# An audio tower on one core: state 0 in front of the residual, expert sums over three steps, loops written out

## The chip, the core and the metric

One Trainium2 core runs the whole kernel. Its engines: PE multiplies matrices, DVE, ACT and POOL work elementwise, SP issues transfers. Each runs its own program in order and waits on semaphores. The metric is the device time in microseconds from start to end, the median of several runs.

## What is computed

Eight batches of 750 x 256 inputs pass through a tokenizer, a state space mixer and a mixture of eight experts, the latter two with residuals:

```python
h = relu((layernorm(x.reshape(8, 375, 512)) * gamma + beta) @ W.T + b)     # tokens: 8 x 375 x 256
u, delta, B, C = split(layernorm(h) @ W_in.T); u = conv4(u) + conv_b; delta = softplus(delta)
for n in range(32):                                                        # states
    s[n] = scan over t of s[n] * exp(delta * A[n]) + B[n] * u              # 256 channels, 375 steps
    y += s[n] * C[n]
h = h + (y + u * D_param) @ W_out.T                                        # residual
x2 = layernorm(h); gate = sigmoid(x2 @ Wg + bg), kept where over 0.5
out = h + sum over e of gate[:, e] * (relu(x2 @ W1[e] + b1[e]) @ W2[e] + b2[e])
```

## The kernel before, in words

The 375 tokens of a batch are three tiles of 125 rows, or 375 columns over 2 x 128 channels. Matrix products of the experts are made of f16 halves, high and low: three products in place of one.

**Phases and steps.** Behind a head that loads and splits the weights and runs batch 0's mixer, the kernel runs eight phases, one for each batch's experts. A phase `f` has 64 steps: eight experts, eight slices of the hidden layer each. In a step PE makes `first` (L603, six products into Z), ACT the relu in f32 (L834) and in f16 (L836), POOL the low half by subtraction (`low`, L1365), and three steps later (LAG) PE makes `second` (L617, nine products into O). `second` rests at steps 3 modulo 8 and runs twice at steps 4 modulo 8. `evacuate` (L845, ACT) takes an expert's sum out of O at steps 2 modulo 8, `gather` (L1376, POOL) adds the three tiles to `acc` at steps 4 modulo 8, and SP stores a finished batch.

**The mixer rides along.** During phase `f`, steps `t = s + 6` of batch `f+1`'s mixer run in step `s` (`timeline`): state `n` has its time at `at_state(n) = -4 + 60 n / 32`, so state 0 of batch `f+2` falls in step 54 of phase `f`. ACT makes a state's decay factors (L815) one step earlier. DVE makes for each of two channel halves the product B u (`drive`, L1156), the scan (L1167) and the product with C (`weigh`, L1180); POOL adds the result to y (L1353). The rows of B and C are broadcast from DRAM by SP, two buffers each, in state order. AT_OUT, at steps 52 and 53, has PE make the output projection from y in two parts (tiles 0 and 1, then tile 2), which ACT moves to `xh` (L770, L773).

**The end of a batch on DVE.** Behind state 31, `boundary` writes dl (L1078) and the eight taps of the convolution (L1084, L1088). `residual` waits for both parts of the projection, adds xh to the tokens (L1099), takes the statistics (L1101, L1105) and the variance (L1107). POOL raises it to the power -1/2 (L1328, step 55). `residual_rows` (L1113) normalises into xh; PE transposes that (L433) at steps 58 and 59, `rows_low` (L1120) makes the low half that the next phase's `first` needs, and `gate_sum` and `gate_rows` the gates. `y_begin` (L1186) writes u * D into y, which PE must have read by then.

The loops: PE, ACT and POOL run phases 1 to 4 in a loop of two turns, DVE and SP batches 2 to 5; the other phases and batches are written out. In the loops waits are for values from registers.

## Time and profile before

| | before |
|---|---|
| median of 3 runs | 1392.72 us (1387.93 to 1397.56) |
| profiled execution | 1390.24 us, span 1388.4 us |
| granted clock, mean | 0.952 |
| busy in the span: PE, DVE, ACT, POOL | 91%, 80%, 79%, 78% |
| first relu of phase 0 | 209.34 us |
| a row of B or C, issue to landing (median) | 3.1 us |

The page lists busy time by engine, the largest groups of instructions and the waits in front of them. PE's ends are modelled; a wait names the instruction that released it. A busy time over a stretch is read together with the stretch's length: what is left is idle.

### The profile page before, as it was taken

What the parts mean: (1) busy time and instruction counts of PE and PEld (TensorE: products, weight loads), DVE (VectorE), ACT (ScalarE), POOL (GpSimd) and SP (SyncE); (2) the same over time, 40 slices, a digit from 0 to 9 for tenths busy, and PEclk for the clock granted to TensorE, in tenths of its full rate; (3) what the DMA queues carried; (4) which work ended last, traced back from release to release, by engine and by line L of the source; (5) the groups of instructions that cost most, each with busy time, mean ns of one, the idle gap of its engine ahead of it and who ended that gap; (6) DMA issues with size and microseconds to landing.
All of it is one profiled execution on the core that took longest, in us unless ns stands there. A gap on an engine that the chain in (4) does not pass through costs nothing. (4 is left out here: it accounts for less than half of the span.)

```text
span 1388.4 us, 27487 instructions
## 1 busy us (share of the span) xinstructions
PE 1261.6 (91%) x8572; PEld 906.9 (65%) x8572; DVE 1108.4 (80%) x1975; ACT 1095.4 (79%) x2021; POOL 1077.3 (78%) x1054
## 2 busy tenths in 40 slices
PE   6576658999999998999999999999999999999997
PEld 4233335677767776777677776777677766777775
DVE  3889779997999899998999799989999899920000
ACT  2799948788878887888788887888788888866674
POOL 1276647997989888887899788988888789965555
PEclk9657769999999999999999999999999999999999
DMA  8575524432443334342443244333434244300000
GB/s 263 154 220 160 175 54 119 111 101 57 116 111 98 88 84 116 97 100 71 119 109 93 58 115 112 98 88 81 115 96 100 60 105 110 96 1 12 1 1 12
DMA packets 99000, 134.57 MB, mean 97 GB/s; under 512 B 9700, under 2 KB 96167, under 8 KB 98846
## 3 DMA queue, kind: packets, MB, share of 16 engines
q1 hardware_dynamic: 92286, 122.23, 33.9%
q10 hardware_dynamic: 6560, 10.49, 2.2%
q8 instruction: 72, 1.18, 0.3%
q14 instruction: 82, 0.67, 0.2%
HBM read 128.84 MB, written 3.84 MB: 96 GB/s over the span
## 5 line engine op out<-in xcount | busy, mean ns | idle before, releaser
L617 PE MATMUL O<-w_hi,fa 128*128 128x256 f16 x3072 | 578.2, 273 | 34.8 <-POOL fa L1365 33.9
L1365 POOL TENSOR_TENSOR fa<-fa 128x375 f16<-128x375 f32 x512 | 448.6, 889 | 121.4 <-ACT fa L836 121.3
L1167 DVE TENSOR_TENSOR_SCAN V<-decay,V 128x375 f32<-128x375 f32 x492 | 458.2, 931 | 30.6 <-ACT decay L815 30.0
L834 ACT ACTIVATE fa<-Z,hb_s,zs 128x375 f32<-128x375 f32 x512 | 344.2, 672 | 151.0 <-PE Z L603 150.1
L1353 POOL TENSOR_TENSOR y<-y,hs 128x750 f32<-128x750 f32 x224 | 370.0, 1652 | 83.3 <-DVE hs L1180 83.2
L617 PE MATMUL O<-w_lo,fa 128*128 128x256 f16 x1536 | 419.1, 273 | 0.0
L617 PEld LDWEIGHTS O<-w_hi,fa 128*128 128x128 f16 x3072 | 301.0, 98 | 111.0 <-POOL fa L1365 53.4
L836 ACT ACTIVATE fa<-Z,hb_s,zs 128x375 f16<-128x375 f32 x512 | 344.9, 674 | 2.4 <-PE O L617 2.4
L815 ACT ACTIVATE decay<-dl,chan_s 128x374 f32<-128x374 f32 x512 | 283.9, 614 | 10.9 <-DVE V L1167 6.8
L1156 DVE TENSOR_TENSOR V<-brow,V 128x375 f32<-128x375 f32 x512 | 269.3, 526 | 17.1 <-DMA brow<-bc_kept 17.1
L1180 DVE TENSOR_TENSOR hs<-crow,V 128x375 f32<-128x375 f32 x492 | 262.9, 534 | 3.6 <-DMA crow<-bc_kept 3.3
L603 PE MATMUL Z<-x2a,w_hi 128*128 128x375 f16 x1024 | 248.7, 325 | 1.9 <-ACT fa L836 1.4
L603 PE MATMUL Z<-fa,w_hi 128*128 128x375 f16 x1024 | 247.2, 324 | 3.0 <-issue 3.0
L617 PEld LDWEIGHTS O<-w_lo,fa 128*128 128x128 f16 x1536 | 150.0, 98 | 37.1 <-issue 0.2
L603 PE MATMUL Z<-x2a,w_lo 128*128 128x375 f16 x512 | 166.4, 325 | 0.0
L603 PE MATMUL Z<-fa,w_lo 128*128 128x375 f16 x512 | 165.7, 324 | 0.0
L1376 POOL TENSOR_TENSOR fa<-fa 125x256 f32<-125x256 f32 x192 | 144.4, 780 | 2.3 <-ACT fa L845 2.3
L603 PEld LDWEIGHTS Z<-x2a,w_hi 128*128 128x128 f16 x1024 | 99.9, 99 | 53.8 <-issue 7.2
L603 PEld LDWEIGHTS Z<-fa,w_hi 128*128 128x128 f16 x1024 | 99.6, 99 | 53.3 <-issue 9.3
L590 PE MATMUL Z<-hs,ident 128*128 128x375 f32 x128 | 74.7, 731 | 39.8 <-DVE hs L1180 24.7
L845 ACT ACTIVATE fa<-O,gcur 125x256 f32<-125x256 f32 x192 | 76.9, 482 | 2.7 <-PE O L617 2.7
L590 PEld LDWEIGHTS Z<-hs,ident 128*128 128x128 f32 x128 | 33.5, 283 | 66.8 <-issue 25.9
(172 smaller groups left out, 1033.5 us busy)
## 6 DMA issues: line engine op xcount, KB each, us to landing
brow<-bc_kept SPq DMA_DIRECT2D x256, 187.5 KB, 3.1
crow<-bc_kept SPq DMA_DIRECT2D x256, 187.5 KB, 3.1
x_tok<-in_x SPq DMA_DIRECT2D x42, 125.0 KB
xu<-in_x_t SPq DMA_DIRECT2D x21, 250.0 KB, 3.5
fa<-in_w ACTq DMA_DIRECT2D x4, 1024.0 KB, 7.5
w_hi<-in_w ACTq DMA_DIRECT2D x3, 1024.0 KB, 7.7
w_lo<-in_w ACTq DMA_DIRECT2D x3, 1024.0 KB, 7.1
out<-fa SPq DMA_DIRECT2D x8, 375.0 KB
```

The lines of the kernel that those rows point to most:

```text
L590: last = mm(y_sum[:, h, :], ident[:, :], hs[:, n % SL, h, :], start=(n == 0), stop=(n == NS - 1))
L603: last = mm(Z[:, s % ZR, 0:T], w1p[wp][:, e, k, j * 128:(j + 1) * 128], x2[par][xp][:, k, :], start=(n == 1), stop=(n == 3 * DH))
L617: last = mm(O[:, b, cols], hp[hq][:, s % HR, t * P:t * P + 128], w2p[wp][:, e, j, :], start=(j == 0 and n == 0 and t != 1), stop=(j == HJ ...
L815: fn(decay[:, n % DR, h, 1:T], dl[:, h, 1:T], ACT.Exp, scale=a_s[:, h, n:n + 1]).then_inc(S["decay_ready"], 1)
L834: fn(h32[:, s % HR, :], Z[:, s % ZR, 0:T], ACT.Relu, **args)
L836: fn(hp[0][:, s % HR, 0:T], Z[:, s % ZR, 0:T], ACT.Relu, **args).then_inc(S["relu_done"], 1)
L1156: v.tensor_tensor(drv[:, h, :], brow[:, n % 2, :], u[:, h, :], ALU.mult).then_inc(S["driven"], 1)
L1167: v.tensor_tensor_scan(kept, decay[:, n % DR, h, :], drv[:, h, :], 0.0, ALU.mult, ALU.add).then_inc(S["scan_done"], 1)
L1180: v.tensor_tensor(hs[:, n % SL, h, :], crow[:, n % 2, :], drv[:, h, :], ALU.mult).then_inc(S["weighed"], 1)
L1353: g.tensor_tensor(y[:, :, :], y[:, :, :], hs[:, n % SL, :, :], ALU.add).then_inc(S["y_added"], 1)
L1365: g.tensor_tensor(hp[1][:, s % HR, 0:T], h32[:, s % HR, :], hp[0][:, s % HR, 0:T], ALU.subtract).then_inc(S["lo_done"], 1)
L1376: g.tensor_tensor(acc[:, t, :], acc[:, t, :], tmp[:, t, :], ALU.add).then_inc(S["acc_done"], 1)
```

## The change

State 0 of a batch is worked off by DVE before the previous batch's residual, for which the decays of states 0, 1 and 2 are made at steps -7, -5 and -3 of the mixer (before: -5, -4 and -2). The residual is taken in two pieces, tiles 0 and 1 and then tile 2, each behind its own part of the projection. `residual_rows` moves to state 1, `y_begin` behind the residual; for batch 1 the low half and the gates come one state later as well. The experts' three additions to acc are spread over steps 4, 5 and 6 modulo 8, one tile each. All loops over batches and phases are unrolled. Blank lines are left out:

```diff
--- before.py
+++ after.py
@@ -50,7 +50,7 @@
-AT_STATE, STATE_STEPS, EARLY = -4, 60, 6
+AT_STATE, STATE_STEPS, EARLY = -4, 60, 8
 AT_TOK, AT_T1 = (23, 27, 32), (33, 37, 43)
 AT_BC, AT_DELTA, AT_U = 45, (47, 48), (50, 52)
@@ -64,9 +64,9 @@
 X_HALVES, X_VAR, X_POWER = (1, 3, 5, 7, 9, 11), 12, 20
 TOK_SUM, H_STATS, H_ROWS = (15, 17, 20), (16, 18, 21), (18, 20, 23)
 H_POWER = (29, 33, 39)
-X2_ROWS, X2_LOW, GATE_SUM, GATE_ROWS = 0, 3, 4, 7
+X2_ROWS, X2_LOW, GATE_SUM, GATE_ROWS = 1, 3, 4, 7
 X2_POWER = 61
-FIRST_ROWS, FIRST_LOW, FIRST_GATE_SUM, FIRST_GATE_ROWS = 0, 1, 2, 4
+FIRST_LOW, FIRST_GATE_SUM, FIRST_GATE_ROWS = 2, 3, 5
 LOAD_X, LOAD_T, STORE = (3, 5, 7, 9, 11, 13), (2, 15, 18), 10
@@ -81,6 +81,11 @@
 def at_state(n):
     return AT_STATE + (n * STATE_STEPS) // NS
+
+
+def at_decay(n):
+
+    return (-7, -5, -3)[n] if n < 3 else at_state(n) - 1
 def at_add(n):
@@ -415,9 +420,8 @@
                 load_weights(t)
             batch(0, 0, 2, False)
             batch(1, 1, 2, False)
-            with sp.Fori(1, NB // 2 - 1) as i:
-                batch(2 * i, 0, 2, True)
-                batch(2 * i + 1, 1, 2, True)
+            for b in range(2, NB - 2):
+                batch(b, b % 2, 2, True)
             batch(NB - 2, 0, 1, True)
             batch(NB - 1, 1, 0, True)
             store(NB - 2)
@@ -686,10 +690,8 @@
                     pe.wait_ge(S["bias_total"], 1)
             release()
             phase(0, 0, 2, False)
-            with pe.Fori(1, NB - 3, 2) as i:
-                phase(i, 1, 2, True)
-                phase(i + 1, 0, 2, True)
-            phase(NB - 3, 1, 2, True)
+            for f in range(1, NB - 2):
+                phase(f, f % 2, 2, True)
             phase(NB - 2, 0, 1, True)
             phase(NB - 1, 1, 0, True)
             for s in range(STEPS - LAG, STEPS):
@@ -799,7 +801,7 @@
             def decays(b, s):
                 for n in range(NS):
-                    if s == at_state(n) - 1:
+                    if s == at_decay(n):
                         if n == 0:
                             if isinstance(b, int) and b == 0:
                                 act.wait_ge(S["a_ready_neg"], 1)
@@ -944,10 +946,8 @@
                     experts(f, s, old)
             phase(0, 0, 2, False)
-            with act.Fori(1, NB - 3, 2) as i:
-                phase(i, 1, 2, True)
-                phase(i + 1, 0, 2, True)
-            phase(NB - 3, 1, 2, True)
+            for f in range(1, NB - 2):
+                phase(f, f % 2, 2, True)
             phase(NB - 2, 0, 1, True)
             phase(NB - 1, 1, 0, True)
             evacuate(NB - 1, E - 1)
@@ -955,7 +955,7 @@
         @block.vector
         def _(dve):
             v = nc.vector
-            STEPS_OF_BATCH = 9
+            STEPS_OF_BATCH = 10
             count, base, within = [0], [0], [0]
             def step(ins):
@@ -1095,11 +1095,12 @@
             def residual(b, par):
                 dve.wait_ge(S["h0n_ready"], NT * (b + 1))
-                dve.wait_ge(S["out_ready"], 2 * (b + 1))
-                done(step(v.tensor_tensor(h0[par][:, :, :], h0[par][:, :, :], xh[:, :, :], ALU.add)))
-                for j in range(NT):
-                    n = step(v.bn_stats(st[:, j, :], h0[par][:, j, :]))
-                done(n)
+                for n, tiles in enumerate((slice(0, 2), slice(2, 3))):
+                    dve.wait_ge(S["out_ready"], 2 * b + n + 1)
+                    done(step(v.tensor_tensor(h0[par][:, tiles, :], h0[par][:, tiles, :], xh[:, tiles, :], ALU.add)))
+                    for j in range(NT)[tiles]:
+                        last = step(v.bn_stats(st[:, j, :], h0[par][:, j, :]))
+                done(last)
                 dve.sem_inc(S["dve_passed"], 1)
                 for j in range(NT):
                     n = step(v.bn_aggr(mv[:, j, :], st[:, j, :]))
@@ -1203,8 +1204,6 @@
             def batch(b, par, more, after):
                 soon = isinstance(b, int) and b == 1
-                if after:
-                    residual(b - 1, 1 - par)
                 drive(b, 0, 0)
                 for n in range(NS):
                     if n > 0:
@@ -1216,7 +1215,7 @@
                         x_variance(b + 1)
                     scan(b, n, 0)
                     drive(b, n, 1)
-                    if soon and n == FIRST_ROWS:
+                    if after and n == X2_ROWS:
                         residual_rows(b - 1, 1 - par)
                     for j in range(NT):
                         if more and n == TOK_SUM[j]:
@@ -1224,7 +1223,7 @@
                         if more and n == H_ROWS[j]:
                             normalise(b + 1, 1 - par, j)
                     weigh(b, n, 0)
-                    if n == 0:
+                    if n == 0 and not after:
                         y_begin(b)
                     if after and n == (FIRST_GATE_SUM if soon else GATE_SUM):
                         gate_sum(b - 1)
@@ -1242,14 +1241,15 @@
                             moments(b + 1, j)
                         if more and n == X_HALVES[RF * j + RF - 1]:
                             x_moments(b + 1, j)
-                    if after and not soon and n == X2_ROWS:
-                        residual_rows(b - 1, 1 - par)
                     if after and n == (FIRST_LOW if soon else X2_LOW):
                         rows_low(b - 1, 1 - par)
                     if after and n == (FIRST_GATE_ROWS if soon else GATE_ROWS):
                         gate_rows(b - 1)
                     if n < NS - 1:
                         drive(b, n + 1, 0)
+                    if after and n == 0:
+                        residual(b - 1, 1 - par)
+                        y_begin(b)
                     for t in BY_VECTOR:
                         if isinstance(b, int) and b == 0 and n == (place_of(t, TO_HIGH) - AT_STATE) * NS // STATE_STEPS + 1:
                             weight_low(t)
@@ -1287,12 +1287,11 @@
             count[0] = within[0]
             base[0], within[0] = count[0], 0
             batch(1, 1, True, True)
-            with dve.Fori(2, NB - 2, 2) as i:
-                for m in range(2):
-                    base[0] = count[0] + (i + m - 1) * STEPS_OF_BATCH
-                    within[0] = 0
-                    batch(i + m, m, True, True)
-                    assert within[0] == STEPS_OF_BATCH
+            for b in range(2, NB - 2):
+                base[0] = count[0] + (b - 1) * STEPS_OF_BATCH
+                within[0] = 0
+                batch(b, b % 2, True, True)
+                assert within[0] == STEPS_OF_BATCH
             base[0] = count[0] + (NB - 3) * STEPS_OF_BATCH
             within[0] = 0
             batch(NB - 2, 0, True, True)
@@ -1365,9 +1364,9 @@
                 g.tensor_tensor(hp[1][:, s % HR, 0:T], h32[:, s % HR, :], hp[0][:, s % HR, 0:T],
                                 ALU.subtract).then_inc(S["lo_done"], 1)
-            def gather(f, e):
-
-                for t in range(NT):
+            def gather(f, e, tiles=range(NT)):
+
+                for t in tiles:
                     pool.wait_ge(S["evac_done"], NT * (E * f + e) + t + 2)
                     if e > 0:
                         pool.wait_ge(S["acc_done"], NT * (E * f + e) + t + 1)
@@ -1378,10 +1377,11 @@
             def experts(f, s, old):
                 low(f, s)
-                if s == LAG + 1 and old:
-                    gather(f - 1, E - 1)
-                if s % HJ == LAG + 1 and s > HJ:
-                    gather(f, s // HJ - 1)
+                for t in range(NT):
+                    if s == LAG + 1 + t and old:
+                        gather(f - 1, E - 1, (t,))
+                    if s % HJ == LAG + 1 + t and s > HJ:
+                        gather(f, s // HJ - 1, (t,))
             def weight_scale(t):
@@ -1470,10 +1470,8 @@
                     experts(f, s, old)
             phase(0, 0, 2, False)
-            with pool.Fori(1, NB - 3, 2) as i:
-                phase(i, 1, 2, True)
-                phase(i + 1, 0, 2, True)
-            phase(NB - 3, 1, 2, True)
+            for f in range(1, NB - 2):
+                phase(f, f % 2, 2, True)
             phase(NB - 2, 0, 1, True)
             phase(NB - 1, 1, 0, True)
             gather(NB - 1, E - 1)
```

## Rows read from the trace of the kernel before

**Rows 1.** Busy time by stretch, one expert phase each; columns: stretch, its length, engines, clock.

```profile
209.34:361.70 152.36, 144.55 (x1022) 104.40 (x1020) 144.18 (x266) 126.08 (x244) 128.75 (x124) 0.98 0.39 99
361.70:512.62 150.92, 144.87 (x1049) 106.14 (x1049) 140.34 (x249) 124.76 (x244) 129.73 (x127) 1.00 0.38 96
512.62:667.42 154.80, 146.00 (x1051) 106.62 (x1052) 144.31 (x256) 124.97 (x243) 133.47 (x130) 0.99 0.39 98
667.42:813.05 145.63, 144.52 (x1049) 106.64 (x1047) 135.10 (x242) 124.66 (x242) 125.94 (x124) 1.00 0.37 96
813.05:964.15 151.10, 145.06 (x1049) 106.09 (x1049) 140.57 (x249) 124.77 (x243) 129.68 (x127) 1.00 0.38 96
964.15:1114.83 150.68, 145.07 (x1049) 106.11 (x1049) 140.60 (x247) 124.77 (x244) 130.05 (x127) 1.00 0.37 94
1114.83:1251.40 136.57, 132.60 (x1001) 98.29 (x1002) 102.79 (x181) 112.19 (x215) 120.67 (x121) 1.00 0.31 77
```

**Rows 2.** Page, groups: busy, mean ns, idle before; waits of phase 2: total, times, longest.

```profile
L617 PE MATMUL O<-w_hi,fa 128*128 128x256 f16 x3072 | 578.2, 273 | 34.8 <-POOL fa L1365 33.9
...
PE Z L603 <- issue: 3.0, 1, 3.0
```

**Rows 3.** Timeline of POOL in phase 4: start, length, instruction, idle time before it.

```profile
840.85 1.78 POOL L1353 TENSOR_TENSOR y<-y,hs 128x750 f32<-128x750 f32 x1 [2.42 <-DVE hs L1180]
...
885.23 2.15 POOL L1376 TENSOR_TENSOR fa<-fa 125x256 f32<-125x256 f32 x3
```

**Rows 4.** Timeline of PE in phase 4, where it waited for POOL.

```profile
813.83 0.28 PE L617 MATMUL O<-w_hi,fa 128*128 128x256 f16 x1 [0.98 <-POOL fa L1365]
...
843.49 0.28 PE L617 MATMUL O<-w_hi,fa 128*128 128x256 f16 x1 [1.36 <-POOL fa L1365]
...
889.98 0.28 PE L617 MATMUL O<-w_hi,fa 128*128 128x256 f16 x1 [1.26 <-POOL fa L1365]
```

**Rows 5.** Timeline of DVE where phase 4's batch ends and the next begins.

```profile
929.26 0.98 DVE L1078 SCALAR_TENSOR_TENSOR dl<-xT,sp_s 128x750 f32<-128x750 f32 x1
...
939.88 1.50 DVE L1099 TENSOR_TENSOR h<-h,xh 125x768 f32<-125x768 f32 x1 [5.40 <-ACT xh L773]
...
943.11 0.55 DVE L1156 TENSOR_TENSOR V<-brow,V 128x375 f32<-128x375 f32 x1
...
945.44 1.12 DVE L1186 TENSOR_SCALAR y<-V,chan_s 128x375 f32<-128x375 f32 x2
...
947.32 1.68 DVE L1113 TENSOR_SCALAR xh<-h,mv,rs 125x256 f32<-125x256 f32 x3
...
950.68 0.52 DVE L1156 TENSOR_TENSOR V<-brow,V 128x375 f32<-128x375 f32 x1
```

**Rows 6.** Timeline of ACT over the same stretch.

```profile
934.12 0.69 ACT L834 ACTIVATE fa<-Z,hb_s,zs 128x375 f32<-128x375 f32 x1
...
939.67 1.09 ACT L815 ACTIVATE decay<-dl,chan_s 128x374 f32<-128x374 f32 x2
```

**Rows 7.** Timeline of POOL: the power that gives the residual's scale.

```profile
944.85 0.86 POOL L1328 TENSOR_TENSOR rs<-ve,nhalf 125x3 f32<-125x3 f32 x1
```

**Rows 8.** Timeline of SP: the last row transfer that state 0 needs.

```profile
926.09 0.32 SPq L377 DMA_DIRECT2D crow<-bc_kept  x1
```

**Rows 9.** Timeline of DVE and PE ahead of phase 0.

```profile
194.58 0.96 DVE L1099 TENSOR_TENSOR h<-h,xh 125x768 f32<-125x768 f32 x1 [3.02 <-ACT xh L773]
...
200.34 0.86 PE L433 MATMUL C<-ident,xh 125*128 125x125 f32 x3 [6.28 <-DVE xh L1113]
```

**Rows 10.** Waits of DVE in phase 4: total us, times, longest us.

```profile
DVE V L1167 <- ACT decay L815: 2.7, 2, 1.4
DVE V L1156 <- DMA brow<-bc_kept: 2.0, 1, 2.0
```

**Rows 11.** Busy time by stretch just after PE's wait for issue; clock behind the engines.

```profile
665.20:668.60 3.40, 3.27 (x13) 1.94 (x14) 3.40 (x7) 2.16 (x4) 2.64 (x2) 0.50 0.60 147
```

**Rows 12.** Line 991, DVE: count, then ns least, median and most.

```profile
L991 DVE TENSOR_TENSOR h<-h,tokb_r x24: 410/872/3751, 19.9 to 1034.1; 125x256 f32<-125x256 f32 x24
```

## The prediction

> **What bounds the kernel now.** I read the busy times by stretch first, then the matrix engine's waits, then the timelines of the engines it waits for, then the boundary between two batches. Each stretch of [rows 1] holds one expert phase (64 steps, cut at the first relu of each phase); phase 0 is the first row, phase 6 the last. PE is busy 144.5 to 146.0 us of a full phase, whatever its length: what differs between 145.63 us (phase 3) and 154.80 us (phase 2) is idle PE. Length less busy gives 7.8, 6.0, 8.8, 1.1, 6.0, 5.6 and 4.0 us for phases 0 to 6, 39.3 us in all. Of that, 33.9 us end on POOL's subtraction, which makes the low halves of the hidden activations, and 3.0 us are one wait for "issue" [rows 2]. So PE is the bound, and the only time that an edit which leaves the matmuls alone can return is in these gaps and in what stands ahead of phase 0.
>
> Why POOL is late shows at two places of phase 4. [rows 3] is POOL: at 840.85 its addition to y starts after 2.42 us of waiting for DVE, and at 885.23 the three additions into acc run as one block of 2.15 us, in front of a y addition and the next subtractions. [rows 4] is PE: 0.98 us idle at 813.83, just after another such block, 1.36 us at 843.49 behind the late y addition, 1.26 us at 889.98 behind the block. These three are 3.6 of the phase's 6.0 us; the rest are smaller gaps of the same two kinds, and every full phase but phase 3 repeats them. POOL runs in program order, so a late DVE and a bunched sum both end at PE.
>
> DVE is late because of [rows 5]: it ends the taps of the new batch near 934.5, then stands 5.40 us for the output projection before the residual add at 939.88, and only then starts state 0 of the next batch (943.11).
>
> Phase 3 is an experiment within the trace. The loops of PE, ACT and POOL turn just before it, PE stands 3.0 us, and DVE and POOL gain those 3 us on it. Phase 3, the same code as phase 1, has 1.1 us idle instead of 6.0. A lead of 3 us is thus worth 5 us a phase.
>
> **State 0 ahead of the residual.** Between 943.11 and 947.32 DVE does state 0 and the start of y, 4.2 us, of which the latter is 1.1 us [rows 5]; with the first product of state 1 (about 0.45 us, start to start), 3.6 us of work move into the 5.40 us wait. They need decay 0, both rows and the taps. ACT makes decay 0 at 939.67; two steps earlier is ahead of the relu at 934.12 [rows 6], giving about 935.3, when DVE is at its first product; dl, which ACT then waits for, was written at 929.26 to 930.24 [rows 5], 3.9 us of margin. The two rows are issued by 926.1 [rows 8], and rows take 3.1 us to land (table), so they cost nothing. State 0 ends near 938.3, before the second part of the projection lets the add go at 939.88. The residual's split puts two thirds of the add (two of three tiles) and two of the three statistics ahead of it: the variance comes near 942.0 instead of 943.1. Then y's start, the rest of state 0, state 1's first scan and second product (1.1 + 0.45 + 0.85 + 0.45) reach 944.9. POOL's power stays where it is, at 944.85 to 945.71 [rows 7], so DVE waits 0.8 us, writes the normalised rows at about 945.8 to 947.4, and has by then all that it had before at 951.2 [rows 5]. Lead: 3.8 us, more than phase 3's. The rows come 1.5 us earlier for PE's transposes.
>
> Is there room on DVE? In phase 4 it was busy 140.57 us [rows 1] and idle 10.5: 5.4 for the projection [rows 5], 2.7 for decays, 2.0 for a row [rows 10], little else. The row's wait comes from the store beside it and stays. 140.6 + 2.0 + 0.8 = 143.4 us is then DVE's own phase, under the 145.3 I forecast, but by only 2 us.
>
> **Sums over three steps.** Instructions and durations stay. The subtraction next in line waits for one addition of 0.7 us, not three of 2.15, so comes 1.4 us earlier; the next 0.7 earlier; the third is unchanged. The two waits of PE behind such a block, 0.98 and 1.26 us [rows 4], are both under 1.4. The store of the batch may have to wait for the third addition, under 1 us in SP's queue, with the rows behind it.
>
> **Both.** I leave 0.4 us of idle in each phase, half of phase 3's two counted waits (0.9 in all), on a mean PE busy time of 144.9 for phases 1, 3, 4 and 5: 145.3. Phase 1: 150.92 to 145.3, -5.6. Phase 4: -5.8. Phase 5: -5.4. Phase 6 (busy 132.60): 133.0, -3.6. Phase 3 gains 0.3 only. Phase 0 is busy 144.55 and starts with DVE behind; I keep 1.6 of its 7.8 idle: -6.2.
>
> **All written out.** Phases 1 to 4 leave their loops. The branch is taken once on PE, worth 3.0 us of "issue" [rows 2]; behind it the granted clock fell to its lower level of 1.2 GHz (0.50 of full) for 3.4 us [rows 11], which at half speed loses 1.7 us. With phase 2's six POOL waits, phase 2 goes from 154.80 to 145.3, -9.5. The register arithmetic that goes too is worth little: phase 5, already straight code for PE, took 150.68 beside phase 4's 151.10. Bounds: -0.4 a phase on one side; on the other nothing, as straight code shows no issue wait on PE in phases 5 and 6.
>
> **The head.** Before phase 0 nothing else keeps PE busy, so here state 0 in front is a cost. DVE waited only 3.02 us for the projection [rows 9] and now puts 3.6 us of work there, the split gives some back: variance 1.1 us later. Then y's start and 1.8 us of state 1 stand ahead of the rows, where one product and one scan did, so the rows, for which PE waited 6.28 us, come 2.5 us later. Bounds 1 and 4; I take +2.5.
>
> **Sum.** +2.5 - 6.2 - 5.6 - 9.5 - 0.3 - 5.8 - 5.4 - 3.6 = -33.9 us against the profiled execution's 1390.24 (span 1388.4): 1356.3. The median of the runs shown is 2.5 us higher; against it the same sum is 1358.8. I predict **1357**.
>
> **A rule that speaks against it.** The token addition takes 0.41 us at least, 0.87 in the median and 3.75 at most, always on the same shape [rows 12]. The residual add took 1.50 us at 939.88 but 0.96 at 194.58 [rows 5, 9]. Held DVE work is therefore real here, up to 3.3 us an instruction, and splitting the residual makes two such adds of one. The Trainium skill (SBUF — State Buffer, "SBUF: two separate sides") states it as an exclusive lock on a shared port pair, taken by a DVE instruction with two SBUF inputs or by a GpSimd instruction, the loser blocked for the whole of the other. By that rule the forecast would lose whatever POOL runs beside the two adds; the spread sums leave POOL gaps of 1 us and more there, so I keep 0.5 us as included.
>
> **Rivals.**
> 1. *Forecast*, 1357. Chance 0.64.
> 2. *The lead is lost.* If SP's rows or ACT's decays keep DVE where it was, only the sums help: of the 6 us in a phase the 1.36 us behind DVE [rows 4] stay, and I count 0.9 of the smaller gaps with them. Six phases give back 14 us less: 1371. Against it: phase 3 kept its lead to its end, with 1.1 us idle in all [rows 1]. Chance 0.12.
> 3. *DVE becomes the bound.* With 2 us of room, 4 us more of held instructions make a phase 147.4: six phases, 1370. Chance 0.10.
> 4. *No change.* PE busy stretches as its gaps close, or straight code starves PE for instructions: it would take 5 us a phase. No row of the straight phases shows it. 1390. Chance 0.07.
> 5. *Slower: the rows come late at every boundary.* Both residual adds held for 3.3 us each put the rows 6.6 us later; less the 1.5 us gained, PE stands 5.1 us at the transposes, and then runs at the lower clock, 1.7 us as in [rows 11]: 6.8 us at seven boundaries, 48 us, less 34: 1407. PE first waits from 1.5 us of holding at a boundary, and the loss outweighs the gain from 4.7 (34 / 7 + 1.5 - 1.7); a dl later than 934 does the same through ACT. Chance 0.07.
>
> **Range and chances.** About 1% is what a measurement of this kernel can tell from no change. Best case: all idle PE time and two losses at the lower clock gone (phase 0 had one too: its clock is 0.98 in [rows 1]), no cost in the head: 39.3 + 3.4 = 43 us, 1349. Cases 2 and 3 reach 1371; a third of the way on to case 4 is 1378. Range 1348 to 1378. Faster by over 1%: cases 1 to 3 less a tail, 0.84. Within 1%: 0.09. Slower: 0.07.
>
> **What would show it.** Right: phases 1 to 5 each 145 to 146 us with PE busy unchanged near 145; the wait for the projection before the residual add from 5.4 to under 2 us; DVE's waits for decays grown from 2.7; POOL's sums as single additions with subtractions between; no issue wait of 3 us; phase 0 starting 1 to 4 us later. Wrong: PE waiting for xh at the transposes; ACT waiting for dl before a decay; POOL still waiting 2 us for DVE 28 us into a phase; DVE busy above 143 us in a phase.

## The result and the profile after

| | before | after |
|---|---|---|
| median, us (lowest to highest of 19 runs each) | 1394.92 (1387.93 to 1398.69) | 1390.16 (1384.68 to 1398.34) |
| after / before, with its 95% interval | | 0.9966 (0.9951 to 0.9981) |
| span of the profiled execution, us | 1388.4 | 1388.8 |

The change is worth 0.34%, under 5 us. I had predicted 1357 us with a range of 1348 to 1378 us; the time lies above the range, near rival 4 ("no change", 1390), although not by that rival's mechanism.

The stretches from one phase's first relu to the next, phases 0 to 6, columns as in [rows 1] (time, PE, weight load, DVE, ACT, POOL, granted clock, DMA share, GB/s):

```profile
209.73:361.07 151.34, 145.44 (x1026) 105.47 (x1025) 146.45 (x261) 126.26 (x243) 126.98 (x122) 0.98 0.40 98
361.07:510.50 149.43, 144.81 (x1052) 106.07 (x1050) 142.69 (x250) 125.04 (x243) 129.07 (x127) 1.00 0.38 97
510.50:660.63 150.13, 144.99 (x1052) 105.99 (x1050) 143.36 (x250) 125.07 (x243) 129.09 (x127) 1.00 0.38 97
660.63:810.91 150.28, 146.31 (x1052) 106.88 (x1050) 142.72 (x250) 125.06 (x244) 129.11 (x127) 0.99 0.38 96
810.91:961.15 150.24, 144.98 (x1052) 105.95 (x1050) 143.33 (x250) 125.07 (x244) 129.06 (x127) 1.00 0.39 97
961.15:1116.85 155.70, 146.71 (x1052) 106.81 (x1050) 150.72 (x251) 125.39 (x243) 129.30 (x128) 0.99 0.36 90
1116.85:1251.71 134.86, 131.89 (x1000) 98.19 (x998) 101.17 (x175) 112.41 (x216) 118.48 (x120) 1.00 0.30 75
```

Read the first two numbers of each row beside [rows 1]. PE is as busy as before, and the phases that the forecast wanted at 145.3 us take 149.4 to 155.7. Against before, phase 2 is 4.7 us shorter, phase 3 is 4.7 us *longer* and phase 5 is 5.0 us longer. DVE's busy time in phase 4 rose from 140.57 to 143.33 us, on the same work (the residual's addition is in two pieces). Beside it stand 6.5 us of waits (2.5 for decays, 2.0 for a row, 1.67 and 0.31 at the boundary, all below), so DVE has next to nothing left of the 150.24.

The boundary between the two batches in phase 4, DVE (start, duration, instruction, in brackets the wait before it and who ended it); compare [rows 5]:

```profile
935.28 0.69 DVE L1100 TENSOR_TENSOR h<-h,xh 125x512 f32<-125x512 f32 x1
...
937.07 0.62 DVE L1100 TENSOR_TENSOR h<-h,xh 125x256 f32<-125x256 f32 x1 [0.31 <-ACT xh L775]
...
938.65 0.17 DVE L1108 TENSOR_SCALAR ve<-mv 125x3 f32<-125x3 f32 x1
...
943.25 1.63 DVE L1114 TENSOR_SCALAR xh<-h,mv,rs 125x256 f32<-125x256 f32 x3 [1.67 <-POOL rs L1327]
...
953.78 2.32 DVE L1121 TENSOR_TENSOR fa<-xT,fa 128x750 f16<-128x750 f32 x1
```

The edit itself works as it reads: state 0 fills the wait of 5.40 us, of which 0.31 is left. But the lead is used up within the phase. From the timelines, the product B u of state n, counted from the phase's start, against before: state 2 comes 3.25 us earlier, state 4 2.2, state 12 1.6, state 16 1.3, state 24 0.3 us. Without the spread sums (state0_only below) state 2 comes 3.8 us earlier, state 4 3.95, state 12 and state 24 2.6. So by state 12, ahead of the token rows, the spread sums have cost 1 us of the lead. Two causes of it stand in the trace. POOL's power comes late, straight behind one of the three additions, and DVE waits 1.67 us for it (0.83 in state0_only):

```profile
942.34 0.87 POOL L1327 TENSOR_TENSOR rs<-ve,nhalf 125x3 f32<-125x3 f32 x1
```

The low halves (L1121, the last row above) take 2.32 us where they took 1.27 before and 1.13 in state0_only.

The waits of phase 4 (time in all, how many, longest, in us):

```profile
POOL y L1352 <- DVE hs L1181: 10.9, 8, 2.7
...
PE O L621 <- POOL fa L1364: 5.2, 7, 1.4
...
DVE V L1168 <- ACT decay L817: 2.5, 2, 1.5
DVE V L1157 <- DMA brow<-bc_kept: 2.0, 1, 2.0
```

PE still waits 5.2 us a phase for POOL's subtraction (5.7 before). These are its five longest in the order of time. The first, the second and the last stand against waits of 1.36, 0.89 and 1.26 us before (two of them in [rows 4]; the 0.89 was at 848.44):

```profile
839.75 0.28 PE L621 MATMUL O<-w_hi,fa 128*128 128x256 f16 x1 [1.37 <-POOL fa L1364]
...
844.70 0.28 PE L621 MATMUL O<-w_hi,fa 128*128 128x256 f16 x1 [0.90 <-POOL fa L1364]
...
868.37 0.28 PE L621 MATMUL O<-w_hi,fa 128*128 128x256 f16 x1 [0.62 <-POOL fa L1364]
...
872.75 0.28 PE L621 MATMUL O<-w_hi,fa 128*128 128x256 f16 x1 [0.54 <-POOL fa L1364]
...
886.54 0.28 PE L621 MATMUL O<-w_hi,fa 128*128 128x256 f16 x1 [1.15 <-POOL fa L1364]
```

All waits of PE over 0.25 us in phase 4, in us, by their time from the phase's start:

| time | before | state0_only | the change |
|---|---|---|---|
| 0 to 1 | 0.98 | 0.32 | none |
| 17 | 0.50 | none | none |
| 28 to 31 | 1.36 | none | 1.37 |
| 33 to 35 | 0.89 | 0.90 | 0.90 |
| 36 to 38 | 0.74 | 0.74 | none |
| 57 and 62 | none | none | 0.62 and 0.54 |
| 74 to 77 | 1.26 | 1.25 | 1.15 |
| 80 | none | none | 0.44 |

Against state0_only (the change with the sums in one step, see below) the spread sums thus take away 0.32 and 0.74 us, and 0.1 of the 1.25, and bring 1.37, 0.62, 0.54 and 0.44. The wait behind the block at 889.98 ([rows 4]) is not gone with the block: in its place POOL now stands 1.23 us for DVE, its addition to y starts at 883.90, and the subtraction behind that is what PE waits 1.15 us for. The 1.37 us stand behind the same 2.4 us for which POOL waits for DVE as in [rows 3].

Why DVE is late for the third to the fifth is seen ahead of them. DVE's token addition, and what POOL runs beside it:

```profile
853.93 4.64 DVE L991 TENSOR_TENSOR h<-h,tokb_r 125x256 f32<-125x256 f32 x1
```

```profile
853.16 1.73 POOL L1364 TENSOR_TENSOR fa<-fa 128x375 f16<-128x375 f32 x2
854.82 1.81 POOL L1352 TENSOR_TENSOR y<-y,hs 128x750 f32<-128x750 f32 x1
856.56 1.74 POOL L1364 TENSOR_TENSOR fa<-fa 128x375 f16<-128x375 f32 x2
861.04 1.51 POOL L1352 TENSOR_TENSOR y<-y,hs 128x750 f32<-128x750 f32 x1 [2.75 <-DVE hs L1181]
```

The addition takes 0.41 us where nothing disturbs it. Here it lasts from 853.93 to 858.57, and POOL's unbroken run, which began at 837.11, ends at 858.3. Then POOL stands 2.75 us for DVE, its subtractions come late, and PE waits 0.62 and 0.54 us. Over all 24 token additions of the kernel this is 47.3 us against 29.6 before.

Against before only 0.9 us of this is new: there the same addition took 3.74 us, and in state0_only too. What differs is a pause of POOL. In state0_only it waits 0.46 us for ACT ahead of 853.92, and the addition ends in that pause, at 853.73:

```profile
849.99 3.74 DVE L991 TENSOR_TENSOR h<-h,tokb_r 125x256 f32<-125x256 f32 x1
```

```profile
853.92 0.91 POOL L1364 TENSOR_TENSOR fa<-fa 128x375 f16<-128x375 f32 x1 [0.46 <-ACT fa L838]
```

In the change POOL is about 1 us later in the phase, has no such pause, and runs on until it needs DVE's own product. The spread additions themselves are not beside the token addition; they are 4 to 9 us ahead of it, in the same run. The second addition of the phase takes 1.51 us (0.46 in state0_only). It ends inside an unbroken run of POOL, 0.29 us after one instruction of it:

```profile
866.10 1.51 DVE L991 TENSOR_TENSOR h<-h,tokb_r 125x256 f32<-125x256 f32 x1
```

Phase 5 shows the worst of it. DVE's dl, 0.98 us at 926.54 in phase 4, takes 5.80 us one phase later:

```profile
1076.87 5.80 DVE L1078 SCALAR_TENSOR_TENSOR dl<-xT,sp_s 128x750 f32<-128x750 f32 x1
```

```profile
1075.28 1.81 POOL L1352 TENSOR_TENSOR y<-y,hs 128x750 f32<-128x750 f32 x1
1077.01 1.80 POOL L1364 TENSOR_TENSOR fa<-fa 128x375 f16<-128x375 f32 x2
1078.73 1.54 POOL L1352 TENSOR_TENSOR y<-y,hs 128x750 f32<-128x750 f32 x1
1080.20 1.68 POOL L1364 TENSOR_TENSOR fa<-fa 128x375 f16<-128x375 f32 x2
1085.00 0.91 POOL L1364 TENSOR_TENSOR fa<-fa 128x375 f16<-128x375 f32 x1 [3.12 <-ACT fa L838]
```

Everything behind dl slips (ACT's decays, the taps, the projection, the rows), and PE stands at the transposes:

```profile
1100.31 0.52 PE L437 MATMUL C<-ident,xh 125*128 125x125 f32 x3 [3.64 <-DVE xh L1114]
```

### The profile page after: what moved, and what is told of

The parts are those of the page before. It is cut to its first block and busy times, and to the rows that moved or that the text cites. A ratio compares the mean times of both kernels' runs of the same rounds, so it can differ in the third digit from the quotient of the medians.

```text
span 1388.8 us, 25292 instructions
## 1 busy us (share of the span) xinstructions
PE 1261.5 (91%) x8572; PEld 907.0 (65%) x8572; DVE 1135.7 (82%) x1983; ACT 1097.7 (79%) x2021; POOL 1072.6 (77%) x1054
## 5 line engine op out<-in xcount | busy, mean ns | idle before, releaser
L621 PE MATMUL O<-w_hi,fa 128*128 128x256 f16 x3072 | 578.7, 273 | 29.9 <-POOL fa L1364 29.4
L1364 POOL TENSOR_TENSOR fa<-fa 128x375 f16<-128x375 f32 x512 | 455.8, 900 | 130.7 <-ACT fa L838 128.9
L1375 POOL TENSOR_TENSOR fa<-fa 125x256 f32<-125x256 f32 x192 | 140.4, 732 | 2.3 <-ACT fa L847 2.3
L594 PE MATMUL Z<-hs,ident 128*128 128x375 f32 x128 | 70.2, 692 | 40.7 <-DVE hs L1181 24.8
```

The costliest lines, as they stand in the source:

```text
L594: last = mm(y_sum[:, h, :], ident[:, :], hs[:, n % SL, h, :], start=(n == 0), stop=(n == NS - 1))
L621: last = mm(O[:, b, cols], hp[hq][:, s % HR, t * P:t * P + 128], w2p[wp][:, e, j, :], start=(j == 0 and n == 0 and t != 1), stop=(j == HJ ...
L1364: g.tensor_tensor(hp[1][:, s % HR, 0:T], h32[:, s % HR, :], hp[0][:, s % HR, 0:T], ALU.subtract).then_inc(S["lo_done"], 1)
L1375: g.tensor_tensor(acc[:, t, :], acc[:, t, :], tmp[:, t, :], ALU.add).then_inc(S["acc_done"], 1)
```

## The experiments

A table first. Its columns are the ratio to the kernel before, the sum of the 24 token additions on DVE, the same with the 24 relus behind them, DVE's busy time, and all idle time of PE that POOL's subtraction ended (the last four in us, for the whole profiled execution).

| kernel | ratio (95% interval) | token additions | with relus | DVE busy | PE idle behind POOL |
|---|---|---|---|---|---|
| before | 1 | 29.6 | 46.9 | 1108.4 | 33.9 |
| unroll_only: loops written out | 1.0016 (0.9998 to 1.0035) | 35.1 | 53.6 | 1113.0 | 40.4 |
| state0_only: state 0, written out | 0.9889 (0.9851 to 0.9928) | 37.5 | 55.7 | 1125.9 | 24.0 |
| sums_only: sums over three steps, written out | 1.006 (1.004 to 1.008) | 48.1 | 58.7 | 1120.2 | 45.6 |
| after_looped: both, loops kept | 0.9998 (0.998 to 1.0016) | 47.9 | 58.5 | 1131.3 | 31.6 |
| all three (the change) | 0.9966 (0.9951 to 0.9981) | 47.3 | 58.2 | 1135.7 | 29.4 |
| after_no_hold: the change, token addition reading PSUM | 0.9863 (0.9821 to 0.9905) | 9.8 | 40.8 | 1113.7 | 21.1 |
| tokens_psum_after: the change, token rows in PSUM | 0.9851 (0.9822 to 0.9881) | 11.4 | 20.9 | 1101.0 | 17.0 |
| tokens_psum_state0: the same, sums in one step | 0.9848 (0.9822 to 0.9874) | 11.4 | 20.9 | 1101.0 | 15.8 |
| tokens_psum_power60: the same, power one step earlier | 0.9803 (0.9772 to 0.9834) | 11.4 | 20.9 | 1100.8 | 13.9 |
| mixed: the same, sums spread for one expert | 0.988 (0.9846 to 0.9914) | 11.4 | 20.9 | 1109.0 | 7.8 |

Each group of runs has its own measurement of the kernel before (medians 1391.29 to 1394.92 us), so ratios compare across groups and times only within one. Among kernels with the same order of work at the boundary, DVE's busy time and the kernel's time move together: the spread sums add 7.2 us of it and 6.8 us of time without state 0 (unroll_only to sums_only), 9.8 us and 11 us with it (state0_only to the change), nothing and 2 us with the token rows in PSUM; mixed adds 8.2 us of it and 11 us by the ratios. Only a part of it is in the token rows: of the 9.8 us from state0_only to the change they have 2.5, the long dl of phase 5 4.8.

**unroll_only.** The kernel before, with only the loops written out:

```diff
-                batch(2 * i, 0, 2, True)
-                batch(2 * i + 1, 1, 2, True)
+            for b in range(2, NB - 2):
+                batch(b, b % 2, 2, True)
```

> The kernel before with nothing changed but all loops written out. Theory A (the turn of the loop gave phase 3 its lead: PE stood 3.0 us, DVE and POOL caught up, and no token addition was held): without the turn phases 2 and 3 are both about 151 us like phases 1, 4 and 5, 302 us against 300.4 us before, so the whole is the same or up to 2 us slower (ratio 1.000 to 1.002). Theory B (the turn was a plain loss of 3.0 us and 1.7 us at the lower clock, as the prediction had it): phase 2 becomes 150, phase 3 stays 145.6, the whole is 4 to 5 us faster (ratio 0.997).

Measured: 1394.05 us, 1.0016 (0.9998 to 1.0035), as theory A had it. Phase 3:

```profile
666.01:817.47 151.46, 145.06 (x1049) 106.20 (x1049) 140.62 (x249) 124.75 (x243) 129.73 (x127) 1.00 0.38 96
```

The loop's turn, with its 3.0 us of PE idle and the 1.7 us that I counted for the lower clock, is paid back in full: without it phase 2 falls from 154.80 to 150.74 us and phase 3 rises from 145.63 to 151.46. Before, the turn stopped PE but let DVE and POOL run on, so the next phase had less to wait for. Writing out is worth nothing, and the forecast had booked 4.7 us of phase 2 for it.

**state0_only.** The change without its edit to the sums:

```diff
-                for t in range(NT):
-                    if s == LAG + 1 + t and old:
-                        gather(f - 1, E - 1, (t,))
-                    if s % HJ == LAG + 1 + t and s > HJ:
-                        gather(f, s // HJ - 1, (t,))
+                if s == LAG + 1 and old:
+                    gather(f - 1, E - 1)
+                if s % HJ == LAG + 1 and s > HJ:
+                    gather(f, s // HJ - 1)
```

> The changed kernel with the three sums put back into one step (loops still written out): state 0 in front of the residual alone. Theory A (the lead is given back to held DVE instructions): DVE's lead at state 2 is near 3 us and under 1.5 us by state 24; DVE is busy 142 to 144 us in a phase, 2 to 3 more than before; phases 149 to 151 us; whole 1388 to 1394 us. Rival (the spread sums fill POOL's gaps and are what holds DVE): here the lead lasts, the token addition takes about 0.4 us, phases are 146 to 147 us, whole about 1370 us.

Measured: 1376.96 us, 0.9889 (0.9851 to 0.9928). Both numbers of the expectation missed: state 0 alone gains 1.1%, more than the whole change.

```profile
807.93:956.18 148.25, 144.70 (x1049) 106.23 (x1049) 142.26 (x250) 124.64 (x244) 129.28 (x128) 1.00 0.39 98
```

```profile
PE O L621 <- POOL fa L1364: 3.2, 4, 1.2
```

The held token addition is still 3.74 us here, yet most of the lead lasts: 3.8 us at state 2, 2.6 at states 12 and 24, where the change has 0.3 left at state 24.

**sums_only.** The kernel before with the sums over three steps and the loops written out (the lines with a minus above, put in).

> The kernel before with the sums over three steps and the loops written out, residual order unchanged. Theory A: PE's waits behind the block of sums at the start of a phase, at steps 8 and 16 go (2.2 us), those of steps 13, 15 and 25 to 34 stay or grow as in the changed kernel; phases 149.5 to 151 us, whole 1385 to 1393 us. Rival (the sums do nothing, state 0 does it all): the whole is within 1 us of the run with the loops alone written out.

Measured: 1400.84 us, 1.006 (1.004 to 1.008). I had expected a gain; it is a loss.

```profile
826.12:978.15 152.03, 145.25 (x1049) 105.94 (x1049) 142.16 (x249) 125.27 (x244) 128.19 (x127) 1.00 0.38 96
```

Phase 4 of unroll_only takes 150.56 us. PE's own work is the same, 145.25 us; its idle time behind POOL is 45.6 us in the whole run against 40.4 in unroll_only. So the edit that was to make POOL's subtractions come earlier makes them later. Of the waits that theory A wanted gone, that of step 16 (0.74 us) went; the one at the phase's start became two, 0.74 and 0.71 us, and the 1.25 us behind the block 1.15 and 0.45. The token additions, on another engine, show where it comes from: 48.1 us against 35.1, 5.1 us more with their relus, and 7.2 us more in all of DVE's busy time.

**after_no_hold.** The change, with the second operand of the token addition read from PSUM from batch 1 on (some values of the right shape; the token bias is thus left out there):

```diff
-                v.tensor_tensor(h0[par][:, j, :], h0[par][:, j, :], tokb_r[:, :], ALU.add)
+                v.tensor_tensor(h0[par][:, j, :], h0[par][:, j, :], u[0:P, 0, 0:D], ALU.add)
```

> The changed kernel, but from batch 1 on the addition of the tokenizer bias (DVE, line 991) reads its second operand from PSUM (u, as many elements) in place of the bias in SBUF: same instruction, same length, one SBUF input instead of two. The bias of the tokenizer is thereby left out from batch 1 on. Theory A (two SBUF inputs make it wait for a gap in POOL's work): the three additions a batch fall from 4.6, 1.5 and 1.1 us to about 0.5 each, DVE gets back 5 us by step 20, PE's waits at steps 25 to 34 (3 us a phase) go, phases 146 to 148 us, whole 1372 to 1382 us. Rival (POOL is overloaded in itself, the long DVE instruction only shows that it is late): additions get shorter or not, but PE's waits stay, whole within 3 us of the changed kernel.

Measured: 1371.84 us, 0.9863 (0.9821 to 0.9905): 18 us under the change, or 14 us by the two ratios, for one operand of 21 instructions of the same operation and shape. Instructions by source (shortest, median and longest in ns, start of the first and the last):

```profile
L991 DVE TENSOR_TENSOR h<-h,V x21: 398/408/416, 106.5 to 1017.7; 125x256 f32<-125x256 f32 x21
...
L998 DVE TENSOR_SCALAR h<-h x24: 279/452/5189, 21.0 to 1018.5; 125x256 f32<-125x256 f32 x24
```

```profile
846.67 3.68 DVE L998 TENSOR_SCALAR h<-h 125x256 f32<-125x256 f32 x1
```

```profile
803.77:950.38 146.61, 144.42 (x1052) 106.24 (x1050) 139.82 (x250) 124.81 (x244) 128.61 (x127) 1.00 0.39 99
```

All 21 now take 0.40 to 0.42 us (compare [rows 12]), and the phase is 146.61 us. Most of the long hold moved on to the relu behind it, which takes 3.68 us in phase 4 and 0.28 where nothing holds it: it reads and writes SBUF, both in f32, with no second tensor, so a second SBUF tensor is not needed to be held. Additions and relus together fall from 58.2 to 40.8 us. PE's waits of 0.62, 0.54 and 1.15 us are gone and 0.45 is left at 76 us; that behind POOL's 2.4 us, ahead of the token rows, stays in every phase (0.66 to 1.97 us). This is the run that ties the waits behind the token rows to the held instructions.

**tokens_psum_after, tokens_psum_state0, tokens_psum_power60.** Full computation, with the token rows taken out of the contest. DVE scales and adds the bias in PSUM, where PE left the product, and its relu alone writes SBUF; ACT's copy goes, so PE, which had waited for it, waits for DVE's relu, and the third addition comes at state 19 in place of 20:

```diff
-                v.tensor_tensor(h0[par][:, j, :], h0[par][:, j, :], tokb_r[:, :], ALU.add)
+                v.scalar_tensor_tensor(out=C[0:P, 0:D], in0=C[0:P, 0:D], scalar=xrs[:, j:j + 1],
+                                       in1=tokb_r[:, :], op0=ALU.mult, op1=ALU.add)
...
-                v.tensor_scalar(h0[par][:, j, :], h0[par][:, j, :], 0.0, None, ALU.max)
+                v.tensor_scalar(h0[par][:, j, :], C[0:P, 0:D], 0.0, None, ALU.max)
```

The first has the sums over three steps, the second in one step, the third is the second with POOL's power one step earlier (X2_POWER 61 to 60).

> The changed kernel, with the token rows of batch 1 on made by DVE inside PSUM: scale and bias in one instruction from C to C, relu from C to SBUF; ACT's copy is gone. Nothing is left out. No instruction of the pair has two SBUF inputs or goes SBUF to SBUF. In the run that freed the addition alone, the hold moved on to the relu behind it (3.4 us). Theory A (held DVE work sets the phase): both are now free, the pairs take about 0.6 and 0.4 us, DVE gains 5 to 6 us a phase on the changed kernel by state 21, phases 146 to 147 us, whole 1362 to 1370 us. Rival (POOL itself is the bound at these steps): no better than the run that freed the addition, 1371.8 us.

> The same token rows inside PSUM, with state 0 in front of the residual and the loops written out, but the three sums in one step as before. Theory A, with the spread sums harmful only through the holds they cause: with the token holds gone the 13 us between the two versions (1377.0 against 1390.2) shrink to under 5 us; this one 1360 to 1367 us, phases 145.5 to 146.5. Rival (the spread sums cost POOL time of their own): the 13 us stay, this one near 1356 us or the other near 1376.

> As tokens_psum_state0, with POOL's power for the residual one step earlier (60 in place of 61). It takes away DVE's wait of 0.8 us for the scale. If DVE is ahead enough by then this is worth nothing (within 2 us); if DVE's lead still sets PE's waits behind steps 13 to 16, up to 0.8 us a phase, 5 us.

Measured: 1374.64, 0.9851 (0.9822 to 0.9881); 1372.85, 0.9848 (0.9822 to 0.9874); 1368.38, 0.9803 (0.9772 to 0.9834). With the token additions out of the way, the two ways to sum differ by 2 us, within the two intervals, where state0_only and the change differ by 13 (11 by the ratios), with intervals that do not touch. The first two times are above what I expected, and the first is no better than after_no_hold, as its rival had it. In both PE waits for the token relu (4.6 to 9.7 us in the whole run), and the normalisations behind it are held longer: 24.1 and 26.4 us in all against 21.1 in after_no_hold. The third is the fastest kernel of the study, 26 us under the kernel before; its step against the second is within the intervals. Phase 4 of the third, and PE's waits in it:

```profile
803.53:949.96 146.43, 144.23 (x1052) 106.51 (x1050) 138.41 (x250) 123.56 (x241) 128.07 (x127) 1.00 0.42 99
```

```profile
PE O L621 <- POOL fa L1372: 1.6, 2, 0.9
PE C L455 <- DVE h L1004: 0.5, 1, 0.5
```

**after_looped.** Both edits, the loops kept.

> Both edits of the change, with the loops of before kept. Theory A: the turn of the loop stands PE for 3 us and gives DVE and POOL the same 3 us, as in phase 3 of before; the whole is within 3 us of the changed kernel (1387 to 1393). Rival (the loops cost 4.7 us by themselves): 1394 to 1396.

Measured: 1393.98 us beside 1394.61, 0.9998 (0.998 to 1.0016). It lies between what was expected (up to 1393) and the rival's 1394, so it tells nothing between the two. By the ratios it is 4.5 us above the change, and the intervals just overlap: that writing out is worth as much in the changed kernel, though nothing in the kernel before, is neither shown nor excluded.

**dl_late, after_again.** Does the long dl belong to a place in the program or to chance? dl is written behind the first tap instead of in front of it:

```diff
-                v.scalar_tensor_tensor(out=dl[:, :, :], in0=dx[:, :, :], scalar=0.0, in1=sp_s[:, :, :],
-                                       op0=ALU.max, op1=ALU.add).then_inc(S["delta_ready"], 1)
...
+                        if k == 0 and h == 1:
+                            v.scalar_tensor_tensor(out=dl[:, :, :], in0=dx[:, :, :], scalar=0.0, in1=sp_s[:, :, :],
+                                                   op0=ALU.max, op1=ALU.add).then_inc(S["delta_ready"], 1)
```

> The changed kernel with one swap on DVE: at the end of a batch dl (two SBUF inputs) is written behind the first tap of the convolution instead of ahead of it, 0.5 us later. In phase 4 of the changed kernel dl began 0.14 us ahead of POOL's next subtraction and took 0.98 us; in phase 5 it missed that instant and took 5.80 us, until POOL's run of five instructions ended, after which PE stood 3.64 us at the transposes. Theory A (a DVE instruction with two SBUF inputs waits for a gap in POOL's run): every dl now misses it and takes 4 to 6 us, each of phases 1 to 5 is near 155 us, whole 1408 to 1422 us. Rival (phase 5 was an accident of that execution, from outside): dl takes 1 us, whole within 3 us of the changed kernel.

> The changed kernel once more, for its profile. Theory A (the start of dl stands within 0.2 us of POOL's next instruction): some phases again have a dl of about 1 us, and whether and where a long one of 5 to 6 us turns up differs between executions. Rival (it belongs to batch 6's place in the program): the long one is again in phase 5 and only there.

Measured: dl_late 1390.35 us, 0.9974 (0.9954 to 0.9995), after_again 1394.90 in its one run. I had expected every dl held in dl_late and 1408 to 1422 us; one of seven was. All three rows are of dl_late (dl by source, then phases 3 and 4):

```profile
L1082 DVE SCALAR_TENSOR_TENSOR dl<-xT,sp_s x7: 932/1272/5225, 186.4 to 1084.5; 128x750 f32<-128x750 f32 x7
...
664.19:819.37 155.18, 146.44 (x1052) 106.76 (x1050) 149.75 (x251) 125.28 (x244) 129.55 (x128) 0.99 0.36 94
819.37:968.45 149.08, 144.79 (x1052) 106.12 (x1050) 142.76 (x249) 125.05 (x243) 128.60 (x126) 1.00 0.38 97
```

And after_again:

```profile
L1078 DVE SCALAR_TENSOR_TENSOR dl<-xT,sp_s x7: 978/994/5799, 187.7 to 1082.1; 128x750 f32<-128x750 f32 x7
```

The same kernel again has one long dl of the same 5799 ns, in the same phase 5, as the rival had it; with dl at another place the long one (5225 ns) is in phase 3, and that phase takes 155.18 us where its neighbour takes 149.08. One held instruction at the start of the taps costs a phase 5 to 6 us. This corrects the simple reading ("held whenever POOL is busy"): POOL was busy beside all seven. In phase 4 of the change dl started at 926.54, just ahead of the end of one POOL instruction, got in, and POOL's next pair took 2.46 us instead of 1.7 to 1.8. The change's profile:

```profile
924.96 1.78 POOL L1352 TENSOR_TENSOR y<-y,hs 128x750 f32<-128x750 f32 x1
926.69 2.46 POOL L1364 TENSOR_TENSOR fa<-fa 128x375 f16<-128x375 f32 x2
```

In phase 5 dl started almost equally close to such an end (1076.87, y's addition ending at 1077.09) and lost. The edge is sharp: from batch 2 on, the 16 that got in before, in the change and in after_again began 0.17 to 0.20 us ahead of such an end, and the two that lost 0.21; in dl_late, where dl starts elsewhere, five began 0.47 to 0.48 us ahead and got in, and the one at 0.50 lost. What decides it in so small a difference I have not found.

**state0_power60.** state0_only with POOL's power one step earlier.

```diff
-X2_POWER = 61
+X2_POWER = 60
```

> State 0 in front of the residual, sums in one step, loops written out, and POOL's power for the residual one step earlier. DVE's wait of 0.83 us for the scale goes. If DVE's lateness at steps 0 to 16 sets PE's waits there, 0.3 to 0.8 us a phase: 1372 to 1375 us, against 1377.0 without it; if not, within 1 us of that.

Measured: 1375.07 us, 0.9861 (0.9822 to 0.99), 1.9 us under state0_only (3.9 by the ratios), within the two intervals: at most a small term. PE's waits behind POOL in phase 4 are 3.0 us in place of 3.2.

**mixed.** tokens_psum_power60, but with the sums over three steps for the first expert of each phase alone, where they were to free PE's wait at step 8 without reaching the token rows:

```diff
+                    if s == HJ + LAG + 1 + t:
+                        gather(f, 0, (t,))
+                if s % HJ == LAG + 1 and s > 2 * HJ:
+                    gather(f, s // HJ - 1)
```

> State 0 first, token rows inside PSUM, power one step earlier, loops written out, and the sums spread over three steps only for expert 0, beside the addition that starts acc: there PE waited 0.74 us behind the block (step 16), and DVE's token work comes later. Theory A: that wait goes and no DVE instruction is held for longer, 0.5 to 0.7 us a phase: 1364 to 1367 us, the fastest of all. Rival (spreading sums costs wherever it is done): 1368 us or more.

Measured: 1376.09 us, 0.988 (0.9846 to 0.9914), 8 us slower than the same kernel with no sum spread (11 by the ratios, whose intervals do not touch), as the rival had it.

PE's waits over the whole execution, largest first, and the normalisation by source:

```profile
PE C L455 <- DVE h L1004: 17.7, 7, 3.8
...
PE O L621 <- POOL fa L1372: 7.8, 12, 0.9
```

```profile
L1027 DVE TENSOR_SCALAR sp_s<-h,mvn,rsn x21: 398/1856/3471, 123.8 to 1033.6; 125x256 f32<-125x256 f32 x21
```

This run has both sides of the trade in one place. The spread sum does what it was meant to: PE's idle time behind POOL falls from 13.9 us (tokens_psum_power60) to 7.8. But the token rows, which PE takes next, come late: 17.7 us of waits where there were 5.3. The longest normalisation (L1027) is 3471 ns, 1856 in tokens_psum_power60. The gain is 6.1 us and the loss 12.4. POOL's pause of 0.46 us (ahead of 848.96 in phase 4 of tokens_psum_power60) is missing here too.

## Why the prediction was wrong, step by step

- *What bounds the kernel*: right for PE, whose busy time stayed near 145 us in every kernel; the gains and losses are its idle time, nearly all behind POOL (in mixed behind the token rows).
- *"Is there room on DVE?"*: wrong. The sum was 140.6 busy, 2.0 for the row and 0.8 for the power, 143.4 us. It left out the 2.7 us for decays that the same paragraph lists, with no reason given for their going; with them it stands at 146.1, above the 145.3 of the forecast. Measured in phase 4 of the change: 143.33 busy, 2.5 for decays, 2.0 for the row, 1.67 for the power and 0.31 for the projection, 149.8 of 150.24 us. The waits for decays went in no run.
- *State 0 ahead of the residual*: right in sign. The wait of 5.40 us shrank to 0.31, decay 0 and the rows came in time, and with the sums in one step the power is waited for 0.83 us and the lead at state 2 is 3.8 us, both as worked out (1.67 and 3.25 in the change). Its worth was mis-sized: a lead of 3 us was to give 5 us a phase, and 3.8 us gave 2.3 in state0_only against unroll_only (150.56 to 148.25 in phase 4). By state 12 2.6 us of the lead are left, and PE keeps 3.2 us of waits where I left 0.4 for both edits.
- *"Phase 3 is an experiment within the trace"*: wrong. Phase 3 had two things that the others lacked, the 3 us of lead and a first token addition that was not held: not shown ahead of the prediction, the three of phase 3 took 0.41, 0.69 and 1.12 us, those of phase 4 3.74, 0.47 and 1.13. I gave the whole 5 us to the lead. state0_only has the lead and the held addition and stands between, at 148.25; after_no_hold, which has the lead and frees the addition, is at 146.61.
- *Sums over three steps, "instructions and durations stay"*: this is the step that failed most. Of the two waits that were to go, the 0.98 us went, but state 0 alone had brought it to 0.32; the 1.26 us became 1.15 and 0.44. DVE's durations did not stay: the power stands behind a spread addition, POOL is later, the pause in which the first token addition ended is missing, and four instructions (two token additions, a normalisation, the low halves) are held for 0.8 to 1.2 us longer than in state0_only (L991 3.74 to 4.64 and 0.46 to 1.51, L1019 0.99 to 1.83, L1121 1.13 to 2.32). That costs 13 us between state0_only and the change (11 by their ratios), and 7 us between unroll_only and sums_only. Held instructions, and not POOL's time for the sums, are the cause as far as two tests show: with the token rows in PSUM the difference is 2 us, and in mixed PE's waits behind POOL fall while those behind the held token rows grow. How the order of the spread additions makes POOL late is read from the traces, not tested.
- *0.5 us for held instructions*: the rule stood in the prediction and was given a tenth of its price. Taking from every DVE instruction of phase 4 the shortest of its kind and adding up what exceeds it by over 0.15 us, the sum is 9.9 us before, 11.1 in state0_only, 13.6 in the change, 10.2 in after_no_hold and 19.6 in the change's phase 5. I looked for holds only beside the two residual adds (0.69 and 0.62 us, which is right: 0.2 us over the shortest) and not at the token rows, dl, the low halves (2.32 us, 1.27 before) and the normalisation. Most of the 9.9 us was there before and so cost nothing new; it is the growth that the forecast lacked.
- The rule of the Trainium skill (SBUF — State Buffer, "SBUF: two separate sides"), that DVE and GpSimd exclude each other for the whole instruction on a shared port, agrees with the direction. By it a loser would wait for one POOL instruction, under 2 us; the traces show 4.64 and 5.80 us, over a run of several, so the measurement decides the size. The second addition, 1.51 us, did end with one POOL instruction.
- *All written out*: wrong on the kernel before, −4.7 us forecast, +0.16% (−0.02 to +0.35) measured; open on the changed one. The turn's stall was real and was slack for the phase behind it.
- *The head*: PE's wait for the rows grew by 1.9 us, for 2.5 forecast. Phase 0 began only 0.4 us later (209.34 to 209.73), as the projection ended 1.3 us earlier in this execution; the same kernel in after_again began phase 0 at 214.04, so two profiles do not settle a term of this size:

```profile
200.97 0.86 PE L437 MATMUL C<-ident,xh 125*128 125x125 f32 x3 [8.19 <-DVE xh L1114]
```

- *Rivals*: the time came out at rival 4's 1390, but PE's matmuls did not stretch. Rival 3 named the mechanism (held instructions use up DVE's room) and priced 4 us of it at 147.4 us a phase. The held time grew by 3.7 us in phase 4, close to its condition, and by 9.3 in phase 5 (10.3 to 19.6), yet phase 4 took 150.24: the 2 us of room were not there, for the missing decay waits. Its chance of 0.10 was too low for the same reason. Three signs of being wrong came true: DVE busy above 143 us in a phase (143.33, for 140.6 in the forecast's own sum), POOL still waiting over 2 us for DVE (2.43, 26 us into the phase), and in phase 5 PE waiting for xh.

## What to carry to other kernels

Before an instruction of GpSimd (POOL) is moved, spread or made to run in a pause, look at what VectorE (DVE) does beside it: in this kernel a long form of a short instruction (3.74 beside 0.41 us on the same shape) showed that the pauses of GpSimd are what VectorE lives on, and one block with a pause behind it was cheaper than three pieces without. Before an engine is given room in a forecast, add up all its waits: one left out (2.7 us here) was more than the room itself. Where one phase of a loop is faster than its like, compare the durations in both before the difference is given to one cause. A stall at a loop's turn is only worth its length if the engines that the next phase waits for stood too.

## What I had not expected of the hardware

- A VectorE instruction of 0.41 us that begins inside an unbroken run of GpSimd instructions can end with the run, not with the instruction beside it: 4.64 us over a run that ended 0.27 us before it, 5.80 us for dl over four entries of the timeline. Another ends with one of its instructions (1.51 us).
- If it gets in between two GpSimd instructions, GpSimd pays instead: a pair of subtractions took 2.46 us in place of 1.7 to 1.8.
- It is not bound to two SBUF inputs: a relu of one f32 tensor, SBUF to SBUF, took 3.68 us, and 0.28 free. With an operand in PSUM the addition took 0.40 to 0.42 us in all 21 cases; the multiply and add in PSUM took 0.48 us in the mean (in mixed), the bias still coming from SBUF.
- Left open: which of the two engines wins at the end of a GpSimd instruction, where starts that differ by 0.01 to 0.02 us came out differently, and PE's last waits, 1.6 us a phase, in the fastest kernel.
